# Norm parameters inside the stages' own programs, and the high weight parts of three expert layers on ScalarE

**Profile.** One profiled execution on the slowest core, in us unless ns is written; L12 is line 12 of the kernel. 1 busy time (PEld: TensorE's weight loads), 2 busy tenths in 40 slices (PEclk: granted clock), 3 DMA queues, 4 the chain that ended last, 5 costly groups with the idle time before them and its releaser, 6 DMA issues. The chain is left out here.

```text
span 4655.8 us, 87718 instructions
## 1 busy us (share of the span) xinstructions
PE 4037.3 (87%) x29034; PEld 2742.1 (59%) x29034; DVE 2849.2 (61%) x6892; ACT 2016.2 (43%) x3617; POOL 1003.0 (22%) x1850
## 2 busy tenths in 40 slices
PE   4999999555555899999978999999979999999999
PEld 2555555233333555555545555555568888888888
DVE  5666666599996777777745666666653333333333
ACT  2555555355553455555544445544422222222222
POOL 2433443000000333233314343433420000000000
PEclk8999999766666899999988999999989999999999
DMA  2000000000000000000000000000020000000000
GB/s 91 12 11 9 11 11 7 24 0 0 0 0 13 10 12 9 9 9 9 9 9 6 19 18 18 18 18 18 20 83 28 14 27 14 27 14 27 14 27 14
DMA packets 79349, 80.26 MB, mean 17 GB/s; under 512 B 4880, under 2 KB 76560, under 8 KB 79248
## 3 DMA queue, kind: packets, MB, share of 16 engines
q1 hardware_dynamic: 79248, 78.91, 5.3%
HBM read 53.73 MB, written 25.17 MB: 17 GB/s over the span
## 5 line engine op out<-in xcount | busy, mean ns | idle before, releaser
L632 DVE TENSOR_REDUCE a_neg_max<-psum 128x2 f32<-128x512 f32 x512 | 329.2, 685 | 207.0 <-PE psum L802 205.7
L1301 DVE TENSOR_REDUCE d_neg_max<-psum 128x2 f32<-128x256 f32 (+1 forms) x512 | 261.4, 553 | 285.9 <-PE psum L1464 284.0
L632 DVE TENSOR_REDUCE c_neg_max<-psum 128x2 f32<-128x512 f32 x512 | 329.0, 685 | 133.6 <-PE psum L802 132.6
L533 ACT ACTIVATE c_exps<-psum 128x512 f32<-128x512 f32 x512 | 277.9, 595 | 247.1 <-PE psum L824 247.0
L533 ACT ACTIVATE a_exps<-psum 128x512 f32<-128x512 f32 x512 | 278.0, 594 | 210.9 <-PE psum L824 210.5
L1205 ACT ACTIVATE d_exps<-psum 128x512 f32<-128x512 f32 (+1 forms) x512 | 223.3, 488 | 289.4 <-PE psum L1491 289.3
L2306 PE MATMUL psum<-e_hidden_l,e_e_l_high 128*128 128x512 f32 x1024 | 321.0, 395 | 2.8 <-POOL e_e_l_low L2079 2.8
L821 PE MATMUL psum<-a_q_by_parity,a_k_stationary 32*128 32x512 f32 x1536 | 274.8, 437 | 23.2 <-ACT a_exps L533 22.4
L802 PE MATMUL psum<-c_k_by_parity,c_q_high_low 32*128 32x512 f32 x1536 | 289.9, 443 | 5.4 <-DVE c_neg_max L632 5.4
L802 PE MATMUL psum<-a_k_by_parity,a_q_high_low 32*128 32x512 f32 x1536 | 271.5, 443 | 10.2 <-DVE a_neg_max L632 10.0
L821 PE MATMUL psum<-c_q_by_parity,c_k_stationary 32*128 32x512 f32 x1536 | 266.1, 439 | 3.6 <-ACT c_exps L533 2.8
(11 more groups left out here) (437 smaller groups left out, 10393.1 us busy)
## 6 DMA issues: line engine op xcount, KB each, us to landing
x_all<-in_x_dram SPq DMA_DIRECT2D x4, 2048.0 KB, 15.9
a_ctx<-in_ctx_t_dram SPq DMA_DIRECT2D x32, 256.0 KB, 2.7
c_ctx<-in_ctx_t_dram SPq DMA_DIRECT2D x32, 256.0 KB, 2.6
x_rows<-d_x SPq DMA_DIRECT2D x32, 256.0 KB, 2.2
out_dram<-d_y SPq DMA_DIRECT2D x32, 256.0 KB, 2.3
e_x<-x_rows SPq DMA_DIRECT2D x16, 512.0 KB, 4.3
e_y<-out_dram SPq DMA_DIRECT2D x16, 512.0 KB, 3.7
out_dram<-e_y SPq DMA_DIRECT2D x16, 512.0 KB, 3.2
```

The lines of the kernel that those rows point to most:

```text
L533: s_.activation(EX[:, t], st_bank[t % 3], ACT.Exp).then_inc(exp_done, 1)
L632: v.tensor_reduce(NM[:, :, t, r, m], sc_bank[u % 3].rearrange("p (e k) -> p e k", e=2), AX.X, ALU.max, negate=True).then_inc(sc_used, 1)
L1301: v.tensor_reduce(NM[:, :, t, r, m], sc_bank[u % 3][:, 0:512 if t else 256].rearrange("p (e k) -> p e k", e=2), AX.X, ALU.max, negate=True ...
```

**Timings so far.**

| what | value |
|---|---|
| median of 3 runs | 4641.18 us (4638.00 to 4642.87) |
| profiled execution | 4657.65 us, its span 4655.8 us |
| PE busy | 4037.3 us (87% of the span) |
| DVE, ACT, POOL busy | 2849.2, 2016.2 and 1003.0 us |
| mean granted TensorE clock | 0.922 |
| Block of the norm parameters a, b, c, d, e begins at | 34.1, 877.5, 1464.7, 2408.8 and 3403.2 us |
| Block of the stage A, B, C, D, E begins at | 39.1, 885.6, 1469.6, 2416.9 and 3408.7 us |

**Reference program.**

```python
x = x + tanh(g_xattn[0]) * L0_xattn(layernorm(x), ctx)          # stage A
x = x + tanh(g_ffn[0])   * L0_ffn(layernorm(x), ...)            # stage B: 1.58-bit FFN with an RMS norm
x = x + tanh(g_xattn[1]) * L1_xattn(layernorm(x), ctx)          # stage C: attention over gathered rows
x = x + tanh(g_ffn[1])   * L1_ffn(layernorm(x), ...)            # stages D (causal attention) and E (4 experts)

def _layernorm(x, eps=1e-05):
    m = mean(x, -1); v = var(x, -1)
    return (x - m) / sqrt(v + eps)
# experts of stage E, xf = rms(x) * n2_w:
o0 = gelu(xf @ e0_up.T) @ e0_down.T
o1 = silu(xf @ e1_w1.T) * (xf @ e1_w2.T) @ e1_down.T
o2 = gelu(gelu(gelu(xf @ e2_l1.T) @ e2_l2.T) @ e2_l3.T) @ e2_l4.T
o3 = gelu(gelu(xf @ e3_down.T) @ e3_up.T) @ e3_out.T
```

**Modification.**

`norm_params` opens no Block any more. It returns two functions, `on_vector` and `on_scalar`, with the same instructions in the same order, and a stage calls them at the head of its own VectorE and ScalarE programs. The five norm Blocks are gone, so SP and POOL (and PE) go straight from one stage's Block to the next, while VectorE and ScalarE begin a stage with the chain. The four scratch tiles become one tile that stays allocated (`norm_params`, 128 x 4 x 64). In stage E, ScalarE now makes the high parts of the three plain layers with `ACT.Copy`, after its work on the first group's logits (e3_up, e2_l2) and ahead of the gelus of e3_up (e2_l3); POOL keeps only the subtractions and waits for ScalarE by `w_high_act`.

```diff
             with nc.sbuf_tensor("x_all", [P, NT, D], F32) as self.X:
                 self.load_phase()
-                self.norm_params("a", LN_EPS, None)
                 self.mqa("A")
-                self.norm_params("b", LN_EPS, EPS_NORM)
                 self.bit_ffn()
-                self.norm_params("c", LN_EPS, None)
                 self.mqa("C")
-                self.norm_params("d", LN_EPS, EPS_RMS)
                 self.mha()
-            self.norm_params("e", EPS_RMS, None, raw=True)
             self.experts()
...
-            block = c.enter_context(nc.Block())
...
-            @block.vector
-            def _(dve):
+        def on_vector(dve):
...
+        def on_scalar(act):
+            for k in range(n_roots):
+                act.wait_ge(sq_in, roots_before + k + 1)
+                nc.scalar.activation(T, R, ACT.Sqrt).then_inc(sq_out, 1)
+
+        return on_vector, on_scalar
...
     def mha(self):
         nc, a = self.nc, self.a
+        norm_on_vector, norm_on_scalar = self.norm_params(LN_EPS, EPS_RMS)
...
             @block.scalar
             def _(act):
                 s_ = nc.scalar
+                norm_on_scalar(act)
                 s_.preload_act_table_set("natural_log_exp_and_others")
...
             @block.vector
             def _(dve):
                 v = nc.vector
+                norm_on_vector(dve)
                 dve.wait_ge(w_in, 16 * NW)
...
                     for cc in range(chunks[name]):
                         done += 1
-                        g.tensor_copy(high[:, cc], RAW[name][:, cc]).then_inc(w_high_pool, 1)
-                        pool.wait_ge(w_high_pool, done)
+                        pool.wait_ge(w_high_act, done)
                         g.tensor_tensor(low[:, cc], RAW[name][:, cc], high[:, cc].bitcast(F32), ALU.subtract).then_inc(w_low_pool, 1)
...
+                def high(name):
+                    act.wait_ge(raw_in[name], 16)
+                    for cc in range(chunks[name]):
+                        s_.activation(WT[name][0][:, cc], RAW[name][:, cc], ACT.Copy).then_inc(w_high_act, 1)
+
                 for cc in range(DC):
                     rows_t(0, cc)
                 logits_t(0)
+                high("e3_up")
+                high("e2_l2")
 
                 def step(g, j, n):
                     for name in names[:-1]:
+                        if isinstance(g, int) and g == 0 and name == "e3_up":
+                            high("e2_l3")
```

More of the change, by code:

```diff
@@ L149, in _, with norm_params @@
                 dve.wait_ge(marks, 4)
[L152 removed]
+    def norm_params(self, eps, rms_eps, raw=False):
         nc = self.nc
[L156 to L211 removed]
@@ new lines, in norm_params, with link, rsqrt @@
+        step, sq_in, sq_out = self.np_step, self.np_var, self.np_root
+        roots_before, n_roots = self.np_roots, 1 if rms_eps is None else 2
+        self.np_roots += n_roots
+        V, T, R, U = (self.NORM[:, k] for k in range(4))
+        st, v = self.ST, nc.vector
+        def on_vector(dve):
+            def link(ins):
+                self.np_steps += 1
+                ins.then_inc(step, 1)
+                dve.wait_ge(step, self.np_steps)
+            def rsqrt(out, root, k):
+                v.tensor_scalar(U, R, 0.0, None, ALU.add).then_inc(sq_in, 1)
+                dve.wait_ge(sq_out, roots_before + k)
+                link(v.reciprocal(out, root))
+                link(v.tensor_tensor(U, out, out, ALU.mult))
+                link(v.tensor_tensor(U, U, R, ALU.mult))
+                link(v.tensor_scalar(U, U, -0.5, 1.5, ALU.mult, ALU.add))
+                link(v.tensor_tensor(out, out, U, ALU.mult))
+            mean, rstd, rrms = self.MEAN[:], self.RSTD[:], self.RRMS[:]
+            link(v.tensor_tensor(mean, st[:, :, 1], st[:, :, 4], ALU.add))
+            link(v.tensor_scalar(mean, mean, 0.5, None, ALU.mult))
+            link(v.tensor_tensor(T, st[:, :, 1], st[:, :, 4], ALU.subtract))
+            link(v.tensor_tensor(T, T, T, ALU.mult))
+            link(v.tensor_tensor(V, st[:, :, 2], st[:, :, 5], ALU.add))
+            link(v.tensor_scalar(V, V, 1.0 / D, None, ALU.mult))
+            link(v.tensor_scalar(T, T, 0.25, None, ALU.mult))
+            link(v.tensor_tensor(V, V, T, ALU.add))
+            if raw:
+                link(v.tensor_tensor(T, mean, mean, ALU.mult))
+                link(v.tensor_tensor(V, V, T, ALU.add))
+            link(v.tensor_scalar(R, V, eps, None, ALU.add))
+            rsqrt(rstd, T, 1)
+            if rms_eps is not None:
+                link(v.tensor_tensor(R, V, rstd, ALU.mult))
+                link(v.tensor_tensor(R, R, rstd, ALU.mult))
+                link(v.tensor_scalar(R, R, rms_eps, None, ALU.add))
+                rsqrt(rrms, T, 2)
+                link(v.tensor_tensor(rrms, rrms, rstd, ALU.mult))
```

55 lines of the change are left out of this document (7 added, 48 removed).

**Predicted.** The prediction took PE, busy 87% of the span, to bound the loops, leaving latency at the seams to gain. Seams 27.0 us plus 2.0 us in stage E make 29.0 us: from 4641.18 to 4612.2 us, range 4604 to 4623.

**Effect.** New time over old: 0.993, so faster.

| | before | after |
|---|---|---|
| median, runs on the same chip | 4642.02 us (4638.00 to 4643.16, 4 runs) | 4611.30 us (4605.38 to 4614.07, 4 runs) |
| profiled execution | 4657.65 us, span 4655.8 us | 4605.38 us, span 4603.5 us |
| mean granted TensorE clock | 0.922 | 0.929 |

The ratio is 0.993 with a 95% interval of 0.9908 to 0.9952: 30.7 us less. The forecast was 29.0 us less and 4612.2 us.

What follows compares the result with a forecast made beforehand.

Steps and rivals of the forecast that it cites:

- What bounds it: Whole kernel: PE, busy 87% of the span, bounds the loops; the change can only gain from PE's idle 13%.
- One of the prediction's own signs: Stages A to D: each keeps the same length from first work to last in the profile after.
- The rule for a seam: Start of stages A to E: gains of 4.95, 8.06, 4.8, 5.1 and 4.1 us, 27.0 us in all.
- The fills: POOL's fills beside the norm chain hold VectorE up: 1.5 us lost in D, little in C and E, none in A, B.
- the estimate beside it: Stage D: one stop behind each of the two long fills loses some 1.9 us in place of 1.5.
- The first rival: Seams C, D, E: fills hold the chain their whole length, PE's wait stays; gain 20.4 us, 4620.8 us; chance 13%.
- Part 2: First group of stage E: PE's wait ahead of e2_l2 falls from 2.79 to about 0.8 us, gain 2.0 us.
- The second: Seams and stage E: nothing collides and PE's wait is gone; gain 31.8 us, 4609.4 us; chance 20%.
- The third: Stages A, C, D: a lower granted TensorE clock makes them 1.4% (38 us) longer; 4651 us; chance 2%.
- The fourth: Seams: chain does not run beside DMAs; only barriers and 2.0 us in E gain, 4.5 us, 4636.7 us; chance 3%.
- Sum: Whole kernel: 27.0 us at the seams and 2.0 us in stage E, 29.0 us less.

Runs made afterwards that it cites:

- e6: The kernel before, unaltered, profiled a second time; 4641.12 us, one run.
- e0: The changed kernel again, nothing edited; 4604.24 us (6 runs), ratio 0.992.
- e2: The kernel before with only ScalarE's high parts added, the five norm Blocks kept; 4636.35 us (12 runs), ratio 0.9988.
- e3: The changed kernel, but SP waits for the norm chain's end before each stage's first DMA, Blocks still merged; 4641.97 us (12 runs), ratio 0.9993.
- e1: The changed kernel with the high parts given back to POOL, so only the seams are changed; 4614.38 us (6 runs), ratio 0.9935.

**Why the prediction was right, step by step.**

**What bounds it.** Right. Inside the loops nothing was edited, and what came was latency at the seams. One of the prediction's own signs did not come, though: stages A to D were to keep their length, and A was 18 us shorter. e6 shows why that sign was badly chosen: the kernel before differs from itself by 10 us there.

**The rule for a seam** (the Block begins where the chain began; DMAs land as long after as before; the later of two ends decides) was right in all five. A, B: DMAs behind the chain, with 2.46 and 2.64 us of wait left. C: even (0.04 us of wait in after, 0.25 in e0), where the prediction wanted a wait for DMAs. D, E: the chain, with the first work less than 0.1 us behind it. B, C and E are within 0.4 us of the forecast. In A the weights landed 7.4 us after SP's first DMA, not 7.93, which is the 0.5 us by which A gained more.

**The fills.** The mechanism was right, its size was a little off: D's chain lost 1.87 us where 1.5 stood in the sum, C's lost 0.52 us, all of it within its 0.58 us of slack (some 0.1 us had been set aside), and E's lost nothing (0.3 had been set). By row, the longest stretch was where it was foretold, beside the 1.80 us fill. I had scaled the cost from a row in which both engines read tiles, 0.7 of the POOL instruction's length; the two long fills cost 0.45 and 0.91 us, half of theirs (1.3 had stood for the longer one), and 0.5 us came from the short fills and the AFFINE_SELECT. So 1.5 was near in sum and not in its parts.

The trace of after shows that only some of the chain's instructions wait for a fill at all. By the rule of the Trainium skill (page SBUF — State Buffer, section Who interferes with whom) fills stop a TENSOR_SCALAR in a two-port mode and let a TENSOR_TENSOR pass. The trace agrees: 0.65 and 1.11 for TENSOR_SCALARs that meet a fill, 0.27 for the TENSOR_TENSOR within one, and 0.45 for a TENSOR_TENSOR beside POOL's AFFINE_SELECT, which reads. The rule names the right instructions, which my row could not. That the estimate beside it, 1.9 us from the two long fills, meets the 1.87 is luck: those two cost 1.36. The first rival (chain held for the fills' whole length, 5.5 us in D) is out.

**Part 2.** The direction and the place were right. The term was 2.0 us and stage E gave 3.1 us from its first normalisation to its end (3 to 4 against e6). The step that was off is that splits five and six would both meet POOL's last subtractions. POOL's subtractions did start where I had them, 22.3 us after the first normalisation (22.5 by the forecast's own times), but VectorE had kept up so well that its fifth split was through at 23.0. Only the sixth was held up: 3.23 us from CAST to end, where one alone takes 1.15. It was 0.3 us ahead of PE, not 0.8 behind. A second thing was not in the working at all: both PE's arrival and ScalarE's copies hang on when the granted clock rises in this group, and that differs between executions by 6 us. With an early rise the same edit left a wait of 2.65 us in e2 and added one of 0.91 us. So 2.0, a value between "all" and "nothing", was close for a reason that did not hold: what decides between a wait that is gone and one that stays is the clock's phase, by the traces of before and after on one side and the one trace of e2 on the other.

**The rivals.** The second (nothing collides, 31.8 us) fits part 2 as the changed kernel showed it, but not D. The third (the stages at a lower clock, 38 us lost) did not come; the stage bodies do move by 10 to 20 us between executions, as it supposed, but both ways. The fourth (only barriers and part 2) is refuted by e3, where the overlap alone is taken away and 4642 comes out. Its 2.5 us for the barriers were about right by themselves (2.3), and it had overlooked that the fills take them back (2.8).

**Sum.** 27.7 us at the seams (27.0) and 3.1 us in E (2.0) make 30.8 us (29.0); the medians show 30.7, and the repeat in e0 37. The seams and E are what the change is shown to give; the rest of a single difference is the stages' own spread.

**What to carry to other kernels.**

Where a dependent chain of small instructions has a Block of its own ahead of a Block that opens with DMAs, the two latencies stand in series, and merging makes the seam as long as the longer of the two. Read it off the timeline as "the next stage's DMA delay, moved to where the chain begins, against the chain's end", stage by stage; here that gave each of five seams within 0.6 us. What begins to run beside the chain, such as another engine's fills, has a price that depends on the form of each instruction, and a wait of the main engine in the first group of a loop has to be judged in several executions, since the clock's phase moves it.

**What the runs showed of the hardware that I had not expected.**

The granted clock in the first group of stage E rose 9.3 to 9.7 us after the first normalisation in three traces (e1, e2, e6) and 14.3 to 16.0 us after it in the others. Both ways occur with the same kernel (before: 15.0 and 9.4). Neither part alone decides it: e1 has the new seams, e2 has ScalarE's copies, e6 neither, and the first of those copies starts 9.84 us after the first normalisation, behind all three early rises. But the six traces with both parts all have the late rise, so an early one with the changed kernel was not seen.

In the kernel before, PE waits either way: 2.79 us with the late clock, and 0.99 and 3.01 us with the early one. So e2_l2 starts only 0.8 us sooner with the early clock (28.86 us in place of 29.65), and the stage was not shorter for it (1244.0 us against 1243.1).

PE waits of 3.01 us (e6) and 1.95 us (e1) were followed by some 3 us at a granted clock of 0.5. The waits of 2.79 us in before and 2.65 us in e2 were not.

ScalarE's copies of 128 x 512 from SBUF take 0.54 us each in a row (2.17 us for four), less than the 0.60 us of the row that I had taken for them.

The same loops of stage A took between 809.3 and 830.5 us in ten executions, at mean granted clocks from 0.97 down to 0.94. What sets the clock there stays open.
